# Filler products, routing sums and residual copies moved in a graph-attention and mixture-of-experts kernel

### Which function is being tuned?

```python
ctx = qdgat(x, adj, ...)                 # 4 rounds of typed graph attention, 128 x 128 in each batch
a   = mha(ctx, heads=16)                 # 16 heads of 8 features, then the out projection
h   = layernorm(ctx + a, ln1_g, ln1_b)
gp  = softmax(h @ w_group + b_group)     # 4 groups
g   = argmax(gp)
ep  = softmax(h @ w_expert[g] + b_expert[g])   # 2 experts of a group
e   = 2 * g + argmax(ep)                 # the expert of a token
y   = relu(h @ w1[e] + b1[e]) @ w2[e] + b2[e]
out = x + layernorm(h + y * max(gp) * max(ep), ln2_g, ln2_b)
```

### What was edited?

Fillers: 13 products are put into the flow's rounds -1 to 2, and the single filler of a tile now ends with the eighth tile (t = 7) in place of the fifteenth (t = 14). Table: the first table's steps are spread over later rounds, and what was `first_taken` on VectorE runs on GpSimd at k = 1 of the tile loop. Residuals: for the last four batches ScalarE copies the sum out, and TensorE adds the bias row with a product of its own. Routing: the counts of group 6 are no longer summed on VectorE, TensorE adds both groups' one-hot rows instead, for which `oh_h` has two halves. A few waits on GpSimd change places. In what is left out, `oh_h` becomes `hot`, `p * ROUTE + n` becomes `chain(p, n)`, the bias row is no longer added on VectorE for these batches, and `tile_ends` is split into `tile_sums` and the rest.

```diff
@@ -248,7 +248,7 @@
         ev = sb("ev", [128, GB])
-        oh_h = sb("oh_h", [128, GB, EXPERTS], BF16)
+        oh_h = sb("oh_h", [128, 2, GB, EXPERTS], BF16)
         csum = sb("csum", [128, EXPERTS])
@@ -348,7 +348,7 @@
-            return 3 if t < 2 else 1 if t < FIRST + 2 else 0
+            return 3 if t < 2 else 1 if t < FIRST // 2 + 2 else 0
@@ -383,6 +383,7 @@
         FLOW = range(-LEAD, B + 1)
+        GAPS = {-1: 5, 0: 2, 1: 3, 2: 3}
@@ -402,6 +403,10 @@
         ROUTE = 21
+
+        def chain(p, n):
+
+            return p * ROUTE + n if p < G - 1 else (G - 2) * ROUTE + SLOT_LINK + n
         HOT_LINK, DIFF_LINK, RANK_LINK, SLOT_LINK, SUM_LINK = 11, 12, 13, 18, 21
@@ -695,9 +700,15 @@
                 if b == 0:
-                    pool.wait_ge(S("route_chain"), p * ROUTE + SLOT_LINK)
-                    pool.wait_ge(S("row_x1"), p + 1).then_inc(S("passed"), 1)
-                pool.wait_ge(S("row_ids"), p * GB + b + 1)
+                    pool.wait_ge(S("row_ids"), p * GB + 1)
+                    if p == G - 1:
+                        pool.wait_ge(S("row_x1"), p + 1).then_inc(S("passed"), 1)
+                        pool.wait_ge(S("route_chain"), chain(p, SLOT_LINK))
+                    else:
+                        pool.wait_ge(S("route_chain"), chain(p, SLOT_LINK)).then_inc(S("passed"), 1)
+                        pool.wait_ge(S("row_x1"), p + 1)
+                else:
+                    pool.wait_ge(S("row_ids"), p * GB + b + 1)
                 pool.indirect_dma_start(sorted_rows, bass.IndirectOffsetOnAxis(ap=slot_i[:, p % 2, b:b + 1], axis=0),
@@ -771,8 +782,28 @@
+            def taken_ends():
+
+                pool.wait_ge(S("table_ready"), 2)
+                pool.memset(upto_first[:, 0:1], 0.0).then_inc(S("taken_chain"), 1)
+                pool.memset(taken[:, EXPERTS:EXPERTS + 1], 0.0).then_inc(S("taken_chain"), 1)
+                pool.tensor_scalar(upto_first[:, 1:EXPERTS + 1], cum[:, :], float(FIRST), None, ALU.min)\
+                    .then_inc(S("taken_chain"), 1)
+                pool.wait_ge(S("taken_chain"), 3)
+                pool.tensor_tensor(taken[:, 0:EXPERTS], upto_first[:, 1:EXPERTS + 1], upto_first[:, 0:EXPERTS],
+                                   ALU.subtract).then_inc(S("taken_chain"), 1)
+                pool.wait_ge(S("taken_chain"), 4)
+                pool.tensor_tensor(turn[:, :], taken[:, 1:EXPERTS + 1], taken[:, 0:EXPERTS], ALU.subtract)\
+                    .then_inc(S("taken_chain"), 1)
+                pool.wait_ge(S("taken_chain"), 5)
+                pool.tensor_scalar(turn[:, :], turn[:, :], float(N), float(REGION), ALU.mult, ALU.add)\
+                    .then_inc(S("taken_chain"), 1)
+                pool.tensor_scalar(t_base[:, :], C("tile")[:, 0:LATER], taken[:, 0:1], float(N), ALU.add, ALU.mult)\
+                    .then_inc(S("taken_chain"), 1)
+
             def rest(k):
                 if k == 1:
+                    taken_ends()
                     norm1_power(G - 1)
@@ -1154,9 +1185,14 @@
-                g, b = divmod(v, GB)
+                last = v >= B - GB
+                if last:
+                    pe.matmul(HB, C("ident")[:, 0:1].broadcast_to([128, N]),
+                              rowv[:, RCOLS["bo"][0]:RCOLS["bog"][1]], start=True, stop=False)
+                    pe.matmul(HB, ctx_t[:, v * N:(v + 1) * N], cst[:, 0:D + LOGITS], start=False, stop=False)
                 pe.wait_ge(S("ot_ready"), v + 1)
-                pe.matmul(HB, ctx_t[:, v * N:(v + 1) * N], cst[:, 0:D + LOGITS], start=True, stop=False)
+                if not last:
+                    pe.matmul(HB, ctx_t[:, v * N:(v + 1) * N], cst[:, 0:D + LOGITS], start=True, stop=False)
                 pe.matmul(HB, o_t[:, v % 2, :], W("wo", 0, D + LOGITS), start=False, stop=True).then_inc(S("h_mm"), 1)
@@ -1174,17 +1210,26 @@
-                pe.wait_ge(S("route_chain"), p * ROUTE + HOT_LINK)
+                pe.wait_ge(S("route_chain"), chain(p, HOT_LINK))
+                hot = oh_h[:, p % 2, :, :]
+                older = range(GB) if p == G - 1 else ()
                 if counted:
                     for b in range(GB):
-                        pe.matmul(Y1[:, GT // 2:GT // 2 + EXPERTS], ones_h[:, :], oh_h[:, b, :], start=(b == 0), stop=False)
+                        pe.matmul(Y1[:, GT // 2:GT // 2 + EXPERTS], ones_h[:, :], hot[:, b, :], start=(b == 0), stop=False)
+                    for b in older:
+                        pe.matmul(Y1[:, GT // 2:GT // 2 + EXPERTS], ones_h[:, :], oh_h[:, 1 - p % 2, b, :],
+                                  start=False, stop=False)
                     pe.matmul(Y1[:, GT // 2:GT // 2 + EXPERTS], ones_h[:, :], cs_h[:, :], start=False, stop=True)
-                pe.matmul(Y1[:, 0:GB * EXPERTS], before_h[:, :], oh_h[:, :, :].rearrange("p b e -> p (b e)"),
+                pe.matmul(Y1[:, 0:GB * EXPERTS], before_h[:, :], hot.rearrange("p b e -> p (b e)"),
                           start=True, stop=False)
+                for b in older:
+                    pe.matmul(Y1[:, 0:GB * EXPERTS].rearrange("p (b e) -> p b e", b=GB), ones_h[:, :],
+                              oh_h[:, 1 - p % 2, b, :].unsqueeze(1).broadcast_to([128, GB, EXPERTS]),
+                              start=False, stop=False)
                 for b in range(GB - 1):
...
                     pe.matmul(Y1[:, (b + 1) * EXPERTS:GB * EXPERTS].rearrange("p (b e) -> p b e", b=later),
-                              ones_h[:, :], oh_h[:, b, :].unsqueeze(1).broadcast_to([128, later, EXPERTS]),
+                              ones_h[:, :], hot[:, b, :].unsqueeze(1).broadcast_to([128, later, EXPERTS]),
                               start=False, stop=False)
@@ -1250,6 +1295,12 @@
                     gate_folds()
+
+            def fill(u):
+
+                room = HB if u < GB else Y0
+                for _ in range(GAPS.get(u, 0)):
+                    pe.matmul(room[:, 0:D], C("before"), C("ones"), start=True, stop=True)
@@ -1279,6 +1330,9 @@
                     residual(u - 4)
+                if u == -1:
+                    pe.wait_ge(msg_evac, STEPS + 1)
+                fill(u)
                 if batch(u + LEAD):
@@ -1317,7 +1371,7 @@
                 if k == 5:
-                    pe.wait_ge(S("route_chain"), (G - 2) * ROUTE + SUM_LINK)
+                    pe.wait_ge(S("route_chain"), chain(G - 2, RANK_LINK))
                     rank(G - 1, True)
@@ -1799,37 +1857,20 @@
-            def first_full():
-
-                then(dve.tensor_tensor(full[:, :, :], C("start").unsqueeze(1).broadcast_to([128, EXPERTS, 32]),
-                                       wide(spare[:, :]), ALU.is_lt))
-                then(dve.tensor_reduce(nt[:, :], full[:, :, :], AX_X, ALU.add))
-                then(dve.tensor_scalar(hop[:, :], nt[:, :], float(-N), float(REGION), ALU.mult, ALU.add))
-                then(dve.tensor_scalar(t_base[:, 0:FIRST], C("tile")[:, 0:FIRST], float(N), None, ALU.mult))
-
-            def first_ends():
-
-                dve.wait_ge(S("st_mm"), 2 * (B - GB))
-                tile_ends(FIRST)
-
-            def first_rows():
-
-                tile_rows(0, FIRST)
-
-            def first_taken():
-
-                dve.wait_ge(S("table_ready"), 2)
-                then(dve.memset(upto_first[:, 0:1], 0.0))
-                then(dve.tensor_scalar(upto_first[:, 1:EXPERTS + 1], cum[:, :], float(FIRST), None, ALU.min))
-                then(dve.memset(taken[:, EXPERTS:EXPERTS + 1], 0.0))
-                then(dve.tensor_tensor(taken[:, 0:EXPERTS], upto_first[:, 1:EXPERTS + 1], upto_first[:, 0:EXPERTS],
-                                       ALU.subtract))
-                then(dve.tensor_tensor(turn[:, :], taken[:, 1:EXPERTS + 1], taken[:, 0:EXPERTS], ALU.subtract))
-                then(dve.tensor_scalar(turn[:, :], turn[:, :], float(N), float(REGION), ALU.mult, ALU.add))
-                then(dve.tensor_scalar(t_base[:, :], C("tile")[:, 0:LATER], taken[:, 0:1], float(N), ALU.add, ALU.mult))
+            def first_full(part):
+
+                if part == 0:
+                    then(dve.tensor_tensor(full[:, :, :], C("start").unsqueeze(1).broadcast_to([128, EXPERTS, 32]),
+                                           wide(spare[:, :]), ALU.is_lt))
+                elif part == 1:
+                    then(dve.tensor_reduce(nt[:, :], full[:, :, :], AX_X, ALU.add))
+                else:
+                    then(dve.tensor_scalar(hop[:, :], nt[:, :], float(-N), float(REGION), ALU.mult, ALU.add))
+                    then(dve.tensor_scalar(t_base[:, 0:FIRST], C("tile")[:, 0:FIRST], float(N), None, ALU.mult))
...
+                dve.wait_ge(S("taken_chain"), 7)
                 then(dve.tensor_scalar(cnt[:, :], Y1[:, GT // 2:GT // 2 + EXPERTS], (N - 1) / 2, 1.0 / N, ALU.add, ALU.mult))
@@ -1851,7 +1892,8 @@
                         route(norm, range(12, 13))
-                    residual_out(u - 4)
+                    if u - 4 < B - GB:
```

(51 more changed lines are left out.)

### What did one profiled run look like?

How to read it: one execution, slowest core, us unless ns; L and a number is a source line. 1 busy time by engine, 2 the same in 40 slices (tenths; PEclk the granted TensorE clock), 3 DMA queues, 4 the chain that set the end, 5 groups by cost and what they waited for, 6 DMA issues and landing times. The chain is left out here.

```text
span 531.3 us, 14967 instructions
## 1 busy us (share of the span) xinstructions
PE 482.1 (91%) x4945; PEld 331.7 (62%) x4945; DVE 425.7 (80%) x1190; ACT 380.8 (72%) x1151; POOL 272.5 (51%) x462
## 2 busy tenths in 40 slices
PE   5998889999999999999978999999999878789990
PEld 3765556667776767766534565656565545689990
DVE  2489988888888888999864568888888887898992
ACT  3567688888887888777844767768687754678990
POOL 0485763332222223303623445678788756577774
PEclk9999999999999999999998999999999998989996
DMA  8800799999999200040420000001104113525530
GB/s 345 336 1 2 230 296 300 290 295 283 307 297 301 69 0 0 22 138 1 163 76 2 3 1 2 12 23 51 43 33 182 41 51 100 144 86 146 150 108 10
DMA packets 49955, 65.65 MB, mean 124 GB/s; under 512 B 2509, under 2 KB 45522, under 8 KB 48736
## 3 DMA queue, kind: packets, MB, share of 16 engines
q1 hardware_dynamic: 47104, 58.42, 37.7%
q0 software_dynamic: 2784, 6.37, 3.4%
HBM read 21.04 MB, written 44.19 MB: 123 GB/s over the span
## 5 line engine op out<-in xcount | busy, mean ns | idle before, releaser
L1605 DVE TENSOR_REDUCE nm<-SC 128x8 f32<-128x1024 f32 x64 | 75.4, 1219 | 30.1 <-PE SC L1099 29.4
L2120 ACT ACTIVATE room_p<-ST 128x512 f32<-128x512 f32 (+1 forms) x96 | 64.1, 739 | 37.5 <-PE ST L1118 37.5
L1501 DVE TENSOR_REDUCE room_w<-SC 128x512 f32<-128x2048 f32 x32 | 73.0, 2281 | 1.0 <-PE SC L928 1.0
L600 POOL TENSOR_TENSOR spread<-parts,units 128x48 bf16<-128x48 bf16 x32 | 8.8, 275 | 124.5 <-DVE parts L1476 124.5
L2027 ACT ACTIVATE room_w<-room_w,shift 128x128 f32<-128x128 f32 x128 | 49.7, 390 | 19.4 <-DVE shift L1510 19.4
L2018 ACT ACTIVATE room_w<-ST,cv 128x128 f32<-128x128 f32 x128 | 36.4, 365 | 18.4 <-PE ST L943 18.4
L795 POOL DMA_INDIRECT out<-room_v x39 | 38.2, 981 | 12.5 <-issue 8.2
L701 POOL DMA_INDIRECT sorted_rows<-room_w,slot_i x32 | 33.4, 1042 | 17.7 <-issue 9.3
L943 PEld LDWEIGHTS ST<-room_w 128*128 128x128 f32 x256 | 33.1, 191 | 14.2 <-issue 13.0
L1112 PE MATMUL ST<-room_v,room_w 32*128 32x512 f32 x256 | 37.3, 651 | 4.8 <-DVE room_w L1629 1.9
L2036 ACT ACTIVATE room_w<-room_w,inv 128x128 f32<-128x128 f32 x128 | 41.0, 407 | 0.1
(11 more groups left out here) (302 smaller groups left out, 1330.7 us busy)
## 6 DMA issues: line engine op xcount, KB each, us to landing
sorted_rows<-w SPq DMA_DIRECT2D x8, 4290.0 KB, 38.2
room_v<-sorted_rows SPq DMA_DIRECT2D x39, 130.0 KB
x_t<-xT SPq DMA_DIRECT2D x2, 1024.0 KB, 8.3
ctx_t<-adj SPq DMA_DIRECT2D x1, 2048.0 KB, 16.9
biased_rows<-room_w SPq DMA_DIRECT2D x2, 1024.0 KB, 4.3
room_w<-biased_rows SPq DMA_DIRECT2D x8, 256.0 KB
room_w<-mask SPq DMA_DIRECT2D x1, 1536.0 KB, 19.8
w<-weights SPq DMA_DIRECT2D x1, 1356.0 KB, 8.9
```

The source lines that it names most:

```text
L1501: dve.tensor_reduce(logit[:, :, :], SC[:, :, :].rearrange("p b (i m) -> p b m i", i=TYPES), AX_X, ALU.max)\
L1605: dve.tensor_reduce(nm[:, v % 2, 2 * PER_R * pair:2 * PER_R * (pair + 1)], SC[:, 2 * pair:2 * pair + 2, :].rearrange("p r (i n) -> p (r i) ...
L2120: act.activation(ex[:, v % 2, first:last, :], ST[:, first:last, :], ACT.Exp)\
```

### What were the times without the change?

| | before |
|---|---|
| time, median of 3 runs | 533.03 us (532.96 to 533.29) |
| profiled execution | 533.24 us |
| its span | 531.3 us |
| mean granted TensorE clock | 0.981 |
| TensorE busy | 482.1 us (91%), 4945 products |
| VectorE busy | 425.7 us (80%), 1190 |
| ScalarE busy | 380.8 us (72%), 1151 |
| GpSimd busy | 272.5 us (51%), 462 |

### What happened to the run time?

About level: a run takes 0.43% less time than it did.

The changed kernel takes 530.65 us (median of 6 runs, 530.03 to 531.66) beside 533.23 us for the kernel before on the same chips. The ratio is 0.9957, 95% interval 0.9936 to 0.9978: 0.4% faster, outside the range of the prediction (523.8 to 530.2 us). The profiled execution took 530.71 us.

A forecast was written before the change was run, and what follows sets the result against it. VectorE was taken to set the pace in rounds 27 to 29, GpSimd from the last row scatters on. 1.3 + 3.4 + 0.5 + 0.8 = 6.0 us off 533.03 gave 527.0 us, range 523.8 to 530.2 us.

The forecast's parts named there:

- Fillers at the start of the attention part: Start of attention part: 13 fillers in the first rounds against TensorE's half clock at 280 to 282 us; 1.3 us back.
- The table out of rounds 27 and 28: VectorE, rounds 27 to 29: moving the first tile table gives 1.5 us, and 0.9 us one round later.
- step 3: Last part of the first table: 1.86 us operation colliding with GpSimd replaced by shorter table work, for about 1.0 us.
- The half clock at 446 us: TensorE at 446 to 448 us: half clock may go with the wait; 0.5 us, a weighted part of 1.3 us.
- Copies on ScalarE and three routing steps dropped: Copies moved from VectorE to ScalarE and three routing steps dropped bring the last row scatters perhaps 0.8 us forward.
- Fewer tile fillers bring nothing: Tile loop: taking fillers from tiles 8 to 14, some 0.2 us each on TensorE, brings nothing by itself.
- The fear on the other side: ScalarE copies residuals before normalising the seventh group: later scatters, longer clock dip, 534.5 us; chance of slower 0.05.

### Why was the prediction wrong?

The main cause: the change put the end of the first tile table on VectorE at just the time at which GpSimd computes the norm products of the sixth group. Two VectorE operations that take 0.17 us alone took 1.62 us and 1.24 us, TensorE idled for 3.11 us, and then had half its clock (by the granted clock of two executions, for an estimated 3 to 7 us). One added wait, which holds GpSimd back until the table is written, brought the changed kernel from 530.65 us to 526.82 us; in the second measurements of both, 529.78 us stand against 527.31 us. The wait is thus worth 2.5 to 3.8 us.

The steps of the prediction, one by one, with the lead of the changed kernel's profile over that of the kernel before:

1. *Fillers at the start of the attention part keep the clock up and give 1.3 us.* Right in cause. The granted clock at 280 to 282 us went from 0.50 to 1.00 and the next maximum started 2.0 us earlier. Without these fillers the kernel took 532.22 us, 1.6 us more, an amount that the intervals do not tell from 1.3 us.
2. *The table out of rounds 27 and 28 gives 1.5 and 0.9 us.* Right. The lead grew from 2.0 to 4.1 us by the last maximum, 2.1 us.
3. *The 1.86 us operation that collides with GpSimd is replaced by shorter table work, for 1.0 us.* This step failed. It priced the new operations at what they take alone, though the old one in this very place showed that they would not run alone. By the start of the last turned scores the lead had shrunk from 4.1 to 2.9 us, a loss of 1.2 us in place of a gain of 1.0 us.
4. *The half clock at 446 us may go with the wait, for 0.5 us.* It followed the wait, but the wait grew from 1.92 to 3.11 us, and the half clock stayed and slowed what stood right behind it: by the last exponentials the lead was 1.8 us. When 13 fillers kept TensorE busy in this gap, with the collision left as it was, the clock stayed at 1.00 and the time was 528.47 us, so this half clock costs 1.3 to 2.2 us, and it hangs on step 3.
5. *Copies on ScalarE and three routing steps dropped bring the scatters 0.8 us forward.* This term was wrong too. With the residuals back on VectorE the first scatter of the seventh group moved from 455.92 to 455.88 us, against the kernel with GpSimd's wait, and the time was 527.21 us. The routing steps were not tried alone, but with GpSimd's wait in the kernel before and in the changed one, so without and with these parts of the change, 14.47 us lie between the last exponentials and that scatter in both, and 26.5 and 26.7 us between them and the first output.
6. *Fewer tile fillers bring nothing, as GpSimd's outputs set the pace.* Right in time in both kernels it was tried in: 530.6 us with the fillers, and in the kernel with the wait 526.93 us beside 527.31 us without. The reason holds only while TensorE is ahead. A tile takes TensorE 1.45 us with a filler and 1.23 us without, an output takes GpSimd 1.28 us. When GpSimd's wait was put into the kernel before, with all its fillers, the first output came 4.2 us earlier, the next ones followed by 1.45 us for a while, and 1.6 us were left of the gain.

Why the table met GpSimd again can be read from the two traces. The norm products start as soon as the row scatter before them ends:

```profile
442.10 0.97 POOL L701 DMA_INDIRECT sorted_rows<-room_w,slot_i  x1 [0.30 <-issue]
443.08 1.27 POOL L683 TENSOR_TENSOR room_w<-room_w,rowv 128x512 f32<-128x512 f32 x1
```

That is the kernel before. In the changed kernel the scatter ends at 438.95 us and the products start at 438.96 us. In both they start 6.5 us after the last double maximum starts (436.62 and 432.49 us). When the round came 4.1 us earlier, they came with it, and VectorE's held operation stood 5.9 us behind that maximum before the change and 6.2 us behind it after: the same place in the round.

That the kernel with the added wait took 526.82 us, where the forecast was 527.0 us, does not bear out the sum: its copies and routing steps give nothing, and more came back through the clock than was counted. The range was missed by 0.45 us, and the second measurement, 529.78 us, lies inside it; but the gain was 2.6 and 3.2 us in the two, of 6.0 us forecast.

The fear on the other side, that ScalarE's copies delay the norm of the seventh group and that fewer fillers lengthen the dip of the clock in the tiles, did not come true: its scatters began 1.66 us earlier than before the change, and the clock in the first tiles was 1.00.

On the collision the Trainium skill, "SBUF — State Buffer", in its section "SBUF: two separate sides", says that a VectorE instruction with two SBUF inputs, or in a two-port mode, and a GpSimd instruction that reads SBUF exclude one another for the whole instruction. The trace agrees for the operation with two SBUF inputs: it ended 0.04 us after GpSimd's, and an operation on VectorE with one input in PSUM took its usual time beside the same products in the kernel before (0.29 us at 445.04 us). The other held operation, with one SBUF input (1.24 us, ended 0.03 us after GpSimd's), would have to be in a two-port mode; no run here shows its mode.

### What carries over to other kernels?

When small work moves from one round to another, look at what the other engines do at its new time, not only at whether its own engine has room: an operation that the trace shows at eight times its usual length (1.86 us against 0.24 us) marks a place in the round that will hold up the next operation of its kind too, even when the round itself moves. A wait that holds the other engine back for a moment can be cheaper than any rearrangement; here it was worth 2.5 to 3.8 us where the rearrangement alone gave 2.6 to 3.2 us. In the kernel before, the same wait gave 1.6 us. A gain in the flow does not reach the end in full when another engine then sets the pace. And where TensorE's clock falls after an idle stretch, price a longer wait twice, once for the wait and once for the slow products after it.

### What did the runs show of the hardware?

The collision of VectorE and GpSimd cost an operation on 13 elements of each partition 1.4 us (1.62 us against 0.17 us), and the idle time it made on TensorE cost 1.3 to 2.2 us more through the clock. How long the half clock lasts after such a stretch differs between executions with the same code in this place: in one of the changed kernel to past 448 us, in another the granted clock was 1.00 from 447 us on. Whether it falls at all differs too: behind a gap of 1.30 us up to 273.4 us it stayed at 1.00 in the profile of the kernel before, behind a gap of 1.45 us in the same place it was 0.50 from 274 to 276 us in that of the changed kernel without early fillers, and behind another of 1.30 us, up to 279.0 us, it was 0.50 in the kernel before.

In the first tiles TensorE waits once for VectorE, and the clock behind that wait goes with its length: after 0.86 us in the changed kernel it stayed at 1.00; after 1.65 us (kernel before), 2.46 us (changed kernel with GpSimd's wait), 2.75 us (kernel before with GpSimd's wait) and 2.93 us (table in its old place) it was 0.50 in at least one whole stretch of 2 us. So part of what an earlier flow gains can be lost again there. It need not be: the changed kernel with 13 fillers in its gap reached the tiles as early as the one with the table in its old place, and waited 0.86 us. What makes this wait long in some of the kernels is not shown.
